# Two score passes of a graph kernel: local numbers by one-partition rows and a spreading matmul in place of broadcast transfers

## The chip, the core and the metric

The program runs on one of the eight cores of a Trainium2 chip. The metric is the device time of one execution in microseconds (us), as a median over runs. The core has a matrix engine (TensorE, in the profile PE, and PEld for its weight loads), a vector engine (DVE), a scalar engine (ACT), GpSimd (POOL) and a sync engine (SP) that issues transfers. SBUF is the working memory with 128 partitions, PSUM the memory that PE writes to, and DRAM lies outside the core. Each engine runs its own instruction list in order; semaphores join the lists.

## The reference

The reference normalises x (2500 nodes, 512 channels) and adds three branches; only the first matters here. It is a graph attention of two layers over 40000 edges, which are sorted by their target node:

```python
q = (x @ Wq[l] + bq[l]).reshape(N, H, D)      # N = 2500, H = 8, D = 64
k = (x @ Wk[l] + bk[l]).reshape(N, H, D)
v = (x @ Wv[l] + bv[l]).reshape(N, H, D)
a = (q[dst] * k[src]).sum(-1) * scale          # one score per edge and head
amax = jax.ops.segment_max(a, dst, num_segments=N)
e = jnp.exp(a - amax[dst])
alpha = e / (segment_sum(e, dst)[dst] + 1e-16)
x = segment_sum(alpha[:, :, None] * v[src], dst).reshape(N, C) + (x @ Ws[l] + bs[l]) + enc
```

An MLP, a slice-attention branch and a gated feed-forward layer follow. The change touches only the line `a = (q[dst] * k[src])`.

## The kernel before, in words

The program runs in stages, with a barrier between them: constants and edge indices, then for each of the two layers a projection (q, k, v) and `edge_attention`, then the slice attention, the node MLP and the feed-forward layer. `edge_attention` has two passes. The first, called the score pass here, makes the scores; the second, the value pass, sums the weighted values. A softmax step lies between them.

The sorted edges are cut into 313 edge tiles of 128. The 2500 nodes are 20 node tiles of 128, and an edge tile that reaches over the border of two node tiles is used twice, so a pass has USED = 332 slots, each one edge tile against one node tile. Four slots are a batch; a score pass has BATCHES = 83 batches. For one batch:

- **The key rows.** GpSimd fetches the 128 rows k[src] of an edge tile with one indirect transfer (`gather`, L1242 to L1250, 256 KB each) into a ring of 32 tiles. A gather waits until the third gather before it has landed (`FLIGHT = 3`), and until DVE has used up old ring entries (L1256, at most some 12 tiles ahead of the slot count).
- **The query rows.** q[dst] is a matmul with a one-hot matrix: for each slot, row p of the one-hot tile `hotT` has a one in each column whose edge has local target p. It needs the local target numbers of 512 edges (one batch) in every partition. They lie in DRAM as `local_rows` (332 rows of 128 bf16 numbers). SP brings eight rows at a time, two batches, to all 128 partitions (L1224, a broadcast transfer of 256 KB into one of two buffers `rows_at`). ACT makes |row - p| (`apart`, L1383) and max(0, 1 - that) (`hotT`, L1389, two buffers).
- **The product.** PE multiplies one slot's 128 columns of `hotT` with the node tile's q, in two parts, into one of four PSUM banks `psQ` (L1427: 8 matmuls per batch, each with its weight load). DVE multiplies the bank with the gathered k rows (L1292, four per batch) and sums over 64 channels for each head (L1276, one per batch, placed between the second and third multiply of the next batch).

What sets the order: all lists are written out in full, with no loop. PE begins each batch with `node_tiles` (L1138: a load of four node tile numbers into registers and eight register instructions), waits for `hotT_ready`, and before each slot's matmuls waits until DVE has used that bank for the batch before (`multiplied`, L1425). ACT's second step of batch j waits until PE is through with batch j - 2 (L1387). DVE waits for a whole batch of key tiles at once (`k_arrived`, L1286), a count that SP raises tile by tile after each landing (`arrive`, L1214 to L1216). So SP's list has two jobs in one order: for each block k of eight slots it waits until the buffer is free, issues the row transfer, and then passes on eight landings:

```python
if k >= 2:
    sp.wait_ge(hotT_ready, (k - 1) * (PER_ROWS // B))
sp.dma_start(rows_at[k % 2]..., T["local_rows"][...].partition_broadcast(P)).then_inc(rows_in[k % 2], 16)
if k:
    for t in range((k - 1) * PER_ROWS, ...):
        arrive(t, k_arrived)
```

The four PSUM banks of `psA` belong to the value pass and are not used in the score pass.

Of the kernel before, what the change touches and what calls it, by code (L numbers as in the profile page):

```python
# [14 lines left out]
P = 128  # L15
# [34 lines left out]
BF16 = mybir.dt.bfloat16  # L50
# [3 lines left out]
ACT = mybir.ActivationFunctionType  # L54
# [1081 lines left out]
def node_tiles(nc, engine, T, slot, n):  # L1136

    return nc.values_load_multi_w_load_instructions(T["tile_of"][0:1, bass.ds(slot, n)], engines=[engine.engine],  # L1138
                                                    min_val=0, max_val=NT - 1)[1]
# [8 lines left out]
def edge_attention(nc, a, T, layer, k_dram, v_dram, agg_dram, q_space, y_space, scores):  # L1148


    with ExitStack() as stack:
        m = Memory(nc, stack, f"edge{layer}")
        B, R = 4, 8
        AB = 4
        BATCHES = USED // B
        PER_ROWS = 8
# [13 lines left out]
        cut += 2 * row_bytes  # L1170
        hotT_rows = m.sb("hotT", [P, 2, B * P], F32R)
        hotT = [hotT_rows[:, k, :] for k in range(2)]
        apart = y_space[:, cut:cut + B * P].bitcast(BF16).rearrange("p (k e) -> p k e", k=2)

        pair = y_space[0:H, 0:4 * CH * CH].rearrange("p (a b) -> p a b", a=2 * CH)
# [11 lines left out]

        psQ = [m.ps(f"psQ{i}", [P, C]) for i in range(B)]
        psA = m.ps("psA", [P, 2, 2, C])
        pst = [psQ[i][:].rearrange("p (k e) -> p k e", e=P) for i in range(2)]  # L1190
        pse, psb = psQ[2][0:H, 0:2 * CH], psQ[2][:, 2 * CH:4 * CH]
        wt = psQ[3][:, 0:16 * H].rearrange("p (s u h) -> p s u h", s=2, h=H)
# [1 line left out]

        landed = [m.sem(f"landed{u}") for u in range(NB)]
        rows_in = [m.sem(f"rows_in{half}") for half in range(2)]
        started, hotT_ready, queried, multiplied, reduced, distant, padded = (
            m.sem(x) for x in ("started", "hotT_ready", "queried", "multiplied", "reduced", "distant", "padded"))
        nearby, turned, in_rows, steps, ends_done, ends_in, best_done, best_out, ready, exped, returned, stored = (
            m.sem(x) for x in ("nearby", "turned", "in_rows", "steps", "ends_done", "ends_in", "best_done", "best_out",  # L1200
                               "ready", "exped", "returned", "stored"))
# [9 lines left out]
        with nc.Block() as block:  # L1211
            @block.sync
            def _(sp):
                def arrive(n, signal):  # L1214
                    sp.wait_ge(landed[(n + 1) % NB], n // NB * 16 + 16 if (n + 1) % NB else (n + 1) // NB * 16)
                    sp.sem_inc(signal, 1)  # L1216

                BLOCKS = -(-USED // PER_ROWS)
                for k in range(BLOCKS):
                    n = min(PER_ROWS, USED - k * PER_ROWS)  # L1220
                    if k >= 2:

                        sp.wait_ge(hotT_ready, (k - 1) * (PER_ROWS // B))
                    sp.dma_start(rows_at[k % 2][:, 0:n * P].rearrange("p (u e) -> p u e", u=n),  # L1224
                                 T["local_rows"][k * PER_ROWS:k * PER_ROWS + n, :].partition_broadcast(P)
                                 ).then_inc(rows_in[k % 2], 16)
                    if k == 2:
                        sp.dma_start(masks[:], T["mask_rows"]).then_inc(masks_in, 16)
                    if k:
                        for t in range((k - 1) * PER_ROWS, min(k * PER_ROWS, ET) if k < BLOCKS - 1 else ET):  # L1230
                            arrive(t, k_arrived)

                sp.wait_ge(stored, len(parts))
                sp.sem_inc(v_arrived, V_FIRST - 1)
                for t in range(ET):
                    arrive(ET + t, v_arrived)
# [30 lines left out]

            @block.vector
            def _(vec):
                vec.memset(scores[:, USED * H:], 0.0).then_inc(padded, 1)  # L1270

                def reduce(j):
# [104 lines left out]
            @block.scalar  # L1377
            def _(act):
                for j in range(BATCHES):
                    k, at = divmod(j * B, PER_ROWS)  # L1380
                    if at == 0:
                        act.wait_ge(rows_in[k % 2], k // 2 * 16 + 16)
                    act.activation(apart[:, j % 2, :], rows_at[k % 2][:, at * P:at * P + B * P], ACT.Abs,  # L1383
                                   bias=T["minus_part"][:, 0:1]).then_inc(distant, 1)
                    if j >= 2:

                        act.wait_ge(queried, j * B - B)  # L1387
                    act.wait_ge(distant, j + 1)
                    act.activation(hotT[j % 2], apart[:, j % 2, :], ACT.Relu, bias=1.0, scale=-1.0  # L1389
                                   ).then_inc(hotT_ready, 1)  # L1390
                act.wait_ge(reduced, BATCHES)
                act.wait_ge(padded, 1)
                for n, (g, k) in enumerate(parts):
                    act.copy(near[:, g:g + k, :].rearrange("p k (c h) -> p k c h", c=CH), by_g[:, g:g + k]
                             ).then_inc(nearby, 1)
                for n, (g, k) in enumerate(parts):
                    act.wait_ge(ready, n + 1)
                    act.activation(rows[:, g * P:(g + k) * P], rows[:, g * P:(g + k) * P], ACT.Exp,
                                   scale=float(D) ** -0.5).then_inc(exped, 1)
                act.wait_ge(blank, 1)  # L1400
                act.sem_inc(evicted, 2)
                for d in range(NT):
                    full = act.value_load(T["full_at"][0:1, d:d + 1], min_val=1, max_val=SLOTS + 1)

                    act.wait_ge(summed, full if d < NT - 1 else USED + 1)
                    if d >= AB:

                        act.wait_ge(agg_out[d % AB], d // AB * 16)
                    for e, (lo, hi) in enumerate(halves):
                        act.copy(agg[:, d % AB, lo:hi], psA[:, d % 2, e, 0:hi - lo]).then_inc(kept, 1)  # L1410
                    act.wait_ge(kept, 2 * d + 2)
                    act.copy(psA[:, d % 2, :, 0:C // 2 + H], zeros).then_inc(evicted, 1)
                    act.dma_start(agg_dram[d * P:(d + 1) * P, :], agg[:, d % AB, :]).then_inc(agg_out[d % AB], 16)
                for b in range(AB):
                    act.wait_ge(agg_out[b], 16 * (NT // AB))

            @block.tensor
            def _(pe):
                for j in range(BATCHES):
                    tiles = node_tiles(nc, pe, T, j * B, B)  # L1420
                    pe.wait_ge(hotT_ready, j + 1)
                    for i in range(B):
                        if j:

                            pe.wait_ge(multiplied, j * B + i - B + 1)  # L1425
                        for k in (1, 0):
                            last = pe.matmul(psQ[i][:], hotT[j % 2][:, i * P:(i + 1) * P],  # L1427
                                             one(qp[:, k, bass.ds(tiles[i], 1), :]), start=(k == 1), stop=(k == 0))
                        last.then_inc(queried, 1)
# [11 lines left out]
                for bank in range(2):  # L1441
                    for e in range(2):
                        last = pe.matmul(psA[:, bank, e, 0:C // 2 + H], T["ident"][:], zeros[:, e, :], start=True,
                                         stop=True)
# [1063 lines left out]
```

## Time and profile before

| what | value |
|---|---|
| time, median of 3 runs | 3630.15 us (3601.65 to 3630.74) |
| profiled execution: its own time, its span | 3637.52 us, 3635.8 us |
| busy share of the span: PE, PEld, DVE, ACT, POOL | 74%, 53%, 62%, 23%, 45% |
| score pass of layer 0, of layer 1 | about 345 to 858 us, about 1650 to 2163 us |
| value pass of layer 0 | about 903 to 1370 us |
| mean granted PE clock over the span | 0.814 of full speed |

The shares are means over stages with different limits, so a change of the score passes is read from these two stretches alone. The chain of work that ended last reaches back only into the last stages, and does not show them. "Issue" as the cause of a wait means that no other engine's work ended just before: it can be the engine's own register instructions, a wait for a count that SP passes on, or instructions that come late.

### The profile page before, as it was taken

The numbers are of one execution on the slowest core, as the hardware profiler recorded it, in microseconds if no ns is written. First come the engines' busy times: TensorE is split into PE (matmuls) and PEld (weight loads), VectorE is DVE, ScalarE is ACT, GpSimd is POOL, SyncE is SP. The second block draws the span as 40 slices with busy tenths as digits, with TensorE's granted clock in tenths as the row PEclk, the third lists the DMA queues.
The fourth block names the chain that finished last, engine by engine and source line by source line (L and its number), as shares of the span: only waits on it lengthen the run. The fifth ranks groups of instructions, "written<-read, shape, count | busy, mean of one in ns | idle before, by whom it ended". The sixth has DMA issues, their size and how long they took to land. (4 is left out here: it accounts for less than half of the span.)

```text
span 3635.8 us, 43407 instructions
## 1 busy us (share of the span) xinstructions
PE 2693.9 (74%) x9706; PEld 1943.9 (53%) x9706; DVE 2239.2 (62%) x3502; ACT 824.5 (23%) x1638; POOL 1620.4 (45%) x1559
## 2 busy tenths in 40 slices
PE   2998666564776778996666546777778699969999
PEld 1786333332555556883333324555556576747776
DVE  5664787687555556445778766554546544557655
ACT  0453222121000002002222210000015332326544
POOL 0101566663455660105666653566523234425544
PEclk7999566665888888996666667888888899979999
DMA  2564666663456664436666653566643233251000
GB/s 74 197 206 164 209 202 202 194 191 103 140 169 177 185 190 147 139 125 192 196 204 198 203 158 91 170 173 180 181 155 128 82 122 109 104 184 58 35 35 34
DMA packets 227764, 545.94 MB, mean 150 GB/s; under 512 B 31912, under 2 KB 49938, under 8 KB 227166
## 3 DMA queue, kind: packets, MB, share of 16 engines
q0 software_dynamic: 100160, 328.28, 31.2%
q1 hardware_dynamic: 110110, 183.50, 15.1%
q10 hardware_dynamic: 17280, 31.63, 2.3%
q8 instruction: 94, 1.54, 0.2%
q14 instruction: 120, 0.98, 0.1%
HBM read 461.41 MB, written 81.88 MB: 149 GB/s over the span
## 5 line engine op out<-in xcount | busy, mean ns | idle before, releaser
L1427 PE MATMUL edge_psQ<-layer_q_space,edge_hotT 128*128 x1328 | 619.3, 607 | 407.1 <-issue 269.2
L1472 PE MATMUL edge_psA<-layer_q_space 128*128 128x256 f32 (+1 forms) x2656 | 730.0, 435 | 254.5 <-issue 170.8
L1248 POOL DMA_INDIRECT edge_ring<-v_rows,edges_src x626 | 591.8, 945 | 498.6 <-DVE layer_q_space L1370 273.1
L1472 PEld LDWEIGHTS edge_psA<-layer_q_space 128*128 128x128 f32 x2656 | 554.5, 216 | 429.8 <-issue 340.9
L1248 POOL DMA_INDIRECT edge_ring<-k_rows,edges_src x626 | 592.1, 946 | 406.8 <-issue 163.7
L1427 PEld LDWEIGHTS edge_psQ<-layer_q_space,edge_hotT 128*128 128x128 f32 x1328 | 342.3, 282 | 684.0 <-issue 637.4
L1292 DVE TENSOR_TENSOR layer_y_space<-edge_psQ,edge_ring 128x512 f32<-128x512 f32 x664 | 423.7, 683 | 254.8 <-issue 139.4
L106 PE MATMUL proj_psP<-proj_w,proj_xT 128*128 128x512 f32 x1920 | 471.2, 403 | 13.4 <-DVE proj_w L886 4.8
L106 PEld LDWEIGHTS proj_psP<-proj_w,proj_xT 128*128 128x128 f32 x1920 | 362.1, 191 | 100.2 <-DVE proj_w L886 5.7
L1370 DVE TENSOR_TENSOR layer_q_space<-edge_ring,edge_psQ 128x512 f32<-128x512 f32 x664 | 410.5, 679 | 0.0
L1360 DVE TENSOR_TENSOR layer_q_space<-edge_psQ,edges_local 128x512 f32<-128x512 f32 x166 | 114.4, 689 | 438.7 <-PE edge_psA L1472 235.4
L1276 DVE TENSOR_REDUCE layer_scores<-layer_y_space 128x32 f32<-128x2048 f32 x166 | 377.8, 2276 | 0.1
L2381 POOL TENSOR_TENSOR ffn_sums<-ffn_sums 128x512 f32<-128x512 f32 x110 | 173.1, 1573 | 199.3 <-DVE ffn_sums L2411 199.3
L1410 ACT COPY layer_q_space<-edge_psA 128x256 f32<-128x256 f32 x80 | 26.1, 378 | 942.4 <-PE edge_psA L1472 482.0
L1389 ACT ACTIVATE edge_hotT<-layer_y_space 128x512 fp32r<-128x512 bf16 x166 | 104.6, 630 | 498.7 <-PE edge_psQ L1427 295.7
L1383 ACT ACTIVATE layer_y_space<-layer_y_space,kept_minus_part 128x512 bf16<-128x512 bf16 x166 | 118.2, 712 | 275.9 <-DMA layer_y_space<-local_rows 241.7
L2411 DVE SCALAR_TENSOR_TENSOR ffn_sums<-ffn_psP,kept_means,ffn_sums 128x512 f32<-128x512 f32 x220 | 154.3, 741 | 16.7 <-PE ffn_psP L2305 16.7
L2350 ACT ACTIVATE ffn_sums<-ffn_psP,kept_means 128x512 f32<-128x512 f32 x220 | 139.5, 685 | 79.3 <-PE ffn_psP L2305 77.8
L106 PE MATMUL ffn_psO<-ffn_downT,ffn_hT 128*128 128x512 f32 x660 | 153.2, 391 | 0.0
L106 PEld LDWEIGHTS ffn_psO<-ffn_downT,ffn_hT 128*128 128x128 f32 x660 | 123.0, 188 | 25.2
L106 PE MATMUL mlp_psO<-mlp_w,mlp_hT 128*128 128x512 f32 x480 | 128.8, 426 | 9.1 <-POOL mlp_hT L1757 6.6
L1133 POOL TENSOR_TENSOR proj_enc<-proj_enc,proj_bias 128x512 f32<-128x512 f32 x20 | 27.1, 1356 | 234.4 <-DMA proj_enc<-xn_rows 234.4
(287 smaller groups left out, 2814.0 us busy)
## 6 DMA issues: line engine op xcount, KB each, us to landing
layer_y_space<-local_rows SPq DMA_DIRECT2D x82, 256.0 KB
agg_rows<-layer_q_space ACTq DMA_DIRECT2D x40, 260.0 KB
base_rows<-proj_enc SPq DMA_DIRECT2D x40, 256.0 KB
k_rows<-proj_out ACTq DMA_DIRECT2D x40, 256.0 KB
v_rows<-proj_out ACTq DMA_DIRECT2D x40, 256.0 KB
edge_ring<-k_rows,edges_src POOLq DMA_INDIRECT x626
edge_ring<-v_rows,edges_src POOLq DMA_INDIRECT x626
ffn_downT<-down_rows SPq DMA_DIRECT2D x11, 512.0 KB
```

What stands on the lines that cost most here:

```text
L106: last = pe.matmul(out, left[i], right[j], start=start and n == 0, stop=stop and n == 2)
L1248: pool.indirect_dma_start(ring[:, (n + 1) % NB, :], None, rows, bass.IndirectOffsetOnAxis(ap=T["src"][:, t:t + 1], axis=0)).then_inc(lande ...
L1276: vec.tensor_reduce(scores[:, j * B * H:(j + 1) * B * H], prod[:, at:at + B, :].rearrange("p i (h d) -> p i h d", h=H), AX.X, ALU.add).the ...
L1292: vec.tensor_tensor(prod[:, s % (2 * B), :], psQ[i][:], one(ring[:, bass.ds(arrived[i] % NB, 1), :]), ALU.mult).then_inc(multiplied, 1)
L1360: vec.tensor_tensor(hot[:, s % R:s % R + B, :], lane.unsqueeze(1).to_broadcast([P, B, P]), local[:, s:s + B].unsqueeze(2).to_broadcast([P, ...
L1370: vec.tensor_tensor(wv[:, s % R, 0:C].rearrange("p (h d) -> p h d", h=H), ring[:, bass.ds(arrived[s % B] % NB, 1), :].rearrange("p o (h d) ...
L1383: act.activation(apart[:, j % 2, :], rows_at[k % 2][:, at * P:at * P + B * P], ACT.Abs, bias=T["minus_part"][:, 0:1]).then_inc(distant, 1)
L1427: last = pe.matmul(psQ[i][:], hotT[j % 2][:, i * P:(i + 1) * P], one(qp[:, k, bass.ds(tiles[i], 1), :]), start=(k == 1), stop=(k == 0))
L1472: last = pe.matmul(psA[:, bass.ds(d % 2, 1), e, 0:hi - lo].rearrange("p o w -> p (o w)"), hot[:, s % R, :], wv[:, s % R, lo:hi], start=Fal ...
L2350: act.activation(sums[:, f % 2, j, k, :], psP[k][:], ACT.Copy, scale=W["means"][:, j, f * KC + k:f * KC + k + 1]).then_inc(scaled, 1)
L2381: pool.tensor_tensor(sums[:, f % 2, j, 0, :], sums[:, f % 2, j, 0, :], sums[:, f % 2, j, 1, :], ALU.add).then_inc(summed, 1)
L2411: vec.scalar_tensor_tensor(out=half, in0=psP[k][:], scalar=W["means"][:, j, f * KC + k:f * KC + k + 1], in1=half, op0=ALU.mult, op1=ALU.ad ...
```

## The change

SP brings each block of rows to one partition, and no longer to 128. PE spreads them: a matmul with a 1 x 128 row of ones as weights and the 1 x 512 numbers of a batch as moving data gives the same numbers in 128 partitions, in a PSUM bank. The two banks `psB` that it uses are a part of `psA`. ACT's first step reads the bank instead of `rows_at`, so it waits for PE (`spread`) and not for the transfer (`rows_in`). PE issues the spreading matmul of batch j + 1 ahead of batch j's own work, and those of batches 0 and 1 at the start. SP reuses a row buffer as soon as PE has spread it.

```diff
+        ones = m.sb("ones", [1, P], BF16)
+        built = m.sem("built")
+        psB = [psA[:, 1, i, :] for i in range(2)]
...
-                        sp.wait_ge(hotT_ready, (k - 1) * (PER_ROWS // B))
-                    sp.dma_start(rows_at[k % 2][:, 0:n * P].rearrange("p (u e) -> p u e", u=n),
-                                 T["local_rows"][k * PER_ROWS:k * PER_ROWS + n, :].partition_broadcast(P)
+                        sp.wait_ge(spread, (k - 1) * (PER_ROWS // B))
+                    sp.dma_start(rows_at[k % 2][0:1, 0:n * P].rearrange("p (u e) -> p u e", u=n),
+                                 T["local_rows"][k * PER_ROWS:k * PER_ROWS + n, :].rearrange("(p u) e -> p u e", p=1)
...
+                vec.memset(ones[:], 1.0).then_inc(built, 1)
...
-                    k, at = divmod(j * B, PER_ROWS)
-                    if at == 0:
-                        act.wait_ge(rows_in[k % 2], k // 2 * 16 + 16)
-                    act.activation(apart[:, j % 2, :], rows_at[k % 2][:, at * P:at * P + B * P], ACT.Abs,
+                    act.wait_ge(spread, j + 1)
+                    act.activation(apart[:, j % 2, :], psB[j % 2], ACT.Abs,
...
+                def spread_row(j):
+                    k, at = divmod(j * B, PER_ROWS)
+                    if at == 0:
+                        pe.wait_ge(rows_in[k % 2], k // 2 * 16 + 16)
+                    if j >= 2:
+                        pe.wait_ge(distant, j - 1)
+                    pe.matmul(psB[j % 2], ones[:], rows_at[k % 2][0:1, at * P:at * P + B * P], start=True, stop=True
+                              ).then_inc(spread, 1)
+                pe.wait_ge(built, 1)
+                spread_row(0)
                 for j in range(BATCHES):
+                    if j + 1 < BATCHES:
+                        spread_row(j + 1)
                     tiles = node_tiles(nc, pe, T, j * B, B)
                     pe.wait_ge(hotT_ready, j + 1)
```

On PE, at the border of two batches in a score pass, the list before reads as follows. The last matmul of a batch is followed at once by the load of the node tile numbers and the eight register instructions (ISA).

```order
L1427 ISA
L1427 MATMUL edge_psQ<-layer_q_space,edge_hotT 128x512
L1138 TENSOR_LOAD edges_numbers
L1138 ISA x8
L1427 ISA
L1427 MATMUL edge_psQ<-layer_q_space,edge_hotT 128x512
```

At the same border of the changed list (L1443 is the old L1427) one matmul into `psA` stands between the last matmul of a batch and the load.

```order
L1443 ISA
L1443 MATMUL edge_psQ<-layer_q_space,edge_hotT 128x512
L1428 MATMUL edge_psA<-layer_y_space,edge_ones 128x512
L1138 TENSOR_LOAD edges_numbers
L1138 ISA x8
L1443 ISA
L1443 MATMUL edge_psQ<-layer_q_space,edge_hotT 128x512
```

Nothing else of PE's batch has moved; the new row comes once per batch, and twice ahead of the first.

On SP, the transfers of one score pass keep their number, their place among the landings and the one transfer of the masks (used after the pass) behind the third; only their shape differs.

```order
-L1224 DMA layer_y_space<-local_rows 128x1024 x3
-L1228 DMA edge_masks<-mask_rows 128x8066
-L1224 DMA layer_y_space<-local_rows 128x1024 x38
-L1224 DMA layer_y_space<-local_rows 128x512
+L1227 DMA layer_y_space<-local_rows 1x1024 x3
+L1231 DMA edge_masks<-mask_rows 128x8066
+L1227 DMA layer_y_space<-local_rows 1x1024 x38
+L1227 DMA layer_y_space<-local_rows 1x512
```

A block of 256 KB written becomes 2 KB; what moved is only the wait ahead of each, from `hotT_ready` to `spread`.

## Rows read from the trace of the kernel before

**Rows 1.** Busy time by stretch: score pass and value pass of layer 0.

```profile
core 0: us, PE busy (x) PEld busy (x) DVE busy (x) ACT busy (x) POOL busy (x), PEclk, DMA share, GB/s
345.00:858.00 513.00, 314.59 (x664) 174.60 (x664) 386.72 (x416) 106.19 (x166) 323.28 (x342) 0.61 0.67 200
...
903.00:1370.00 467.00, 341.75 (x1237) 258.95 (x1238) 250.47 (x508) 21.35 (x51) 265.64 (x281) 0.85 0.58 168
```

**Rows 2.** Groups by line, 340 to 860 us: busy, mean ns, idle before, releasers.

```profile
L1427 PE MATMUL edge_psQ<-layer_q_space,edge_hotT 128*128 x664 | 314.6, 616 | 198.3 <-issue 119.2 <-DVE layer_y_space L1292 55.2 <-ACT edge_hotT L1389 23.1
L1248 POOL DMA_INDIRECT edge_ring<-k_rows,edges_src x313 | 296.0, 946 | 207.0 <-issue 82.8 <-DMA edge_ring<-k_rows,edges_src 59.6 <-DVE layer_y_space L1292 33.5
L1292 DVE TENSOR_TENSOR layer_y_space<-edge_psQ,edge_ring 128x512 f32<-128x512 f32 x332 | 211.9, 683 | 125.6 <-issue 68.5 <-PE edge_psQ L1427 49.0 <-SPq L1216 7.6
L1383 ACT ACTIVATE layer_y_space<-layer_y_space,kept_minus_part 128x512 bf16<-128x512 bf16 x83 | 59.1, 712 | 104.0 <-DMA layer_y_space<-local_rows 88.7 <-issue 15.3
```

**Rows 3.** Timeline, 530 to 541 us: start, us, engine, [idle before, its releaser].

```profile
534.78 0.94 POOL L1248 DMA_INDIRECT edge_ring<-k_rows,edges_src  x1 [1.64 <-DMA edge_ring<-k_rows,edges_src]
536.03 0.95 POOL L1248 DMA_INDIRECT edge_ring<-k_rows,edges_src  x1 [0.30 <-issue]
...
534.80 1.29 DVE L1292 TENSOR_TENSOR layer_y_space<-edge_psQ,edge_ring 128x512 f32<-128x512 f32 x2 [1.74 <-issue]
...
534.88 0.72 ACT L1383 ACTIVATE layer_y_space<-layer_y_space,kept_minus_part 128x512 bf16<-128x512 bf16 x1 [4.66 <-DMA layer_y_space<-local_rows]
...
530.68 0.32 SPq L1224 DMA_DIRECT2D layer_y_space<-local_rows  x1
```

**Rows 4.** Timeline of DVE, then of PE, 685 to 701 us.

```profile
686.76 2.28 DVE L1276 TENSOR_REDUCE layer_scores<-layer_y_space 128x32 f32<-128x2048 f32 x1
691.35 2.28 DVE L1276 TENSOR_REDUCE layer_scores<-layer_y_space 128x32 f32<-128x2048 f32 x1
...
692.30 1.20 PE L1427 MATMUL edge_psQ<-layer_q_space,edge_hotT 128*128 x4 [0.72 <-ACT edge_hotT L1389]
696.89 4.14 PE L1427 MATMUL edge_psQ<-layer_q_space,edge_hotT 128*128 x8 [0.56 <-issue]
```

**Rows 5.** DVE's reduces (L1276) by stretch: us, busy (count), PEclk, DMA, GB/s.

```profile
372.00:467.00 95.00, 37.42 (x17) 0.52 0.67 201
490.00:560.00 70.00, 30.09 (x14) 0.71 0.69 202
560.00:858.00 298.00, 110.98 (x49) 0.63 0.66 196
...
1676.00:1732.00 56.00, 22.75 (x10) 0.56 0.70 206
1785.00:1880.00 95.00, 38.68 (x17) 0.60 0.67 199
1880.00:2163.00 283.00, 102.40 (x45) 0.66 0.66 195
```

**Rows 6.** PE timeline, 655 to 682 us; last its waits (us, times, longest).

```profile
663.22 4.64 PE L1427 MATMUL edge_psQ<-layer_q_space,edge_hotT 128*128 x8 [5.88 <-issue]
674.72 5.48 PE L1427 MATMUL edge_psQ<-layer_q_space,edge_hotT 128*128 x12 [6.86 <-issue]
...
PE edge_psQ L1427 <- issue: 269.2, 165, 9.0
```

**Rows 7.** PE's L1138 in three stretches: ns min/median/max, first and last start us.

```profile
L1138 PEldq FUSED_REGOPS  x7: 21/696/702, 658.7 to 673.6; - x7
...
L1138 PEldq FUSED_REGOPS  x20: 146/148/151, 676.2 to 696.4; - x20
...
L1138 PEldq FUSED_REGOPS  x310: 2/146/1397, 906.1 to 1369.8; - x155
```

**Rows 8.** The page: the row transfers, and an ACT step that reads PSUM.

```profile
layer_y_space<-local_rows SPq DMA_DIRECT2D x82, 256.0 KB
L2350 ACT ACTIVATE ffn_sums<-ffn_psP,kept_means 128x512 f32<-128x512 f32 x220 | 139.5, 685 | 79.3 <-PE ffn_psP L2305 77.8
```

More of the change, by code:

```diff
@@ L1196, in edge_attention @@
         rows_in = [m.sem(f"rows_in{half}") for half in range(2)]
-        started, hotT_ready, queried, multiplied, reduced, distant, padded = (
-            m.sem(x) for x in ("started", "hotT_ready", "queried", "multiplied", "reduced", "distant", "padded"))
+        started, spread, hotT_ready, queried, multiplied, reduced, distant, padded = (
+            m.sem(x) for x in ("started", "spread", "hotT_ready", "queried", "multiplied", "reduced", "distant", "padded"))
         nearby, turned, in_rows, steps, ends_done, ends_in, best_done, best_out, ready, exped, returned, stored = (
```

## The prediction

> **What bounds the kernel now.** I first read the busy time by stretch. A score pass takes about 513 us; PE is busy for 315 us of it, DVE for 387 us (neighbouring instructions overlap in this sum) and POOL for 323 us, and transfers hold 0.67 of the engines that move data, at 200 GB/s [rows 1]. No engine is full, so the bound is a chain of waits. The reader should see two chains there.
>
> The first is the **gathers**. POOL issues one in 0.95 us, and with the ordinary gap of 0.30 us behind it one starts every 1.25 us [rows 3]; 313 of them would take 391 us. Over the pass POOL is idle another 59.6 us waiting for landings, and 33.5 us waiting for DVE to free the ring [rows 2]. The timeline shows where the first of these come from: SP issues a broadcast of local numbers at 530.68, ACT sees it land at 534.88 (4.2 us later), and inside that window one gather lands late: POOL waits 1.64 us for it until 534.78 and DVE, at 534.80, ends a gap of 1.74 us [rows 3]. DVE's gap is put down to "issue", but it ends 20 ns after POOL's wait for a landing, so it is a wait for key rows. A broadcast moves 256 KB, and there are 82 of this size [rows 8], one for every eight slots. It writes as much as one gather.
>
> The second is the **compute chain**, DVE behind PE. When nothing is late, DVE's reduces start 4.59 us apart (686.76, 691.35), so a batch costs at least 4.58 us [rows 4], and 83 batches 380 us. When counted by stretch, the batches are slower: in layer 0 5.6 us (17 in 95 us), 5.0 us (14 in 70), and then 6.1 us (49 in 298); in layer 1 5.6 us, 5.6 us and 6.3 us (10 in 56, 17 in 95, 45 in 283) [rows 5]. The early stretches hold the waits for key rows. In the late ones another thing is slow: PE stands idle for 5.88 and 6.86 us before two batches, with nothing ended just before [rows 6]. In that stretch its register instructions take 0.70 us each (median 696 ns) where they take 0.15 us (148 ns) in the next [rows 7]. So PE's own instructions come late there, and DVE waits for PE. PE's idle time of this kind is 269.2 us in 165 gaps over both layers [rows 6]; an ordinary gap is about 0.56 us [rows 4], which makes 92 us, so some **175 us** are such stalls.
>
> **The change, part by part.**
>
> *Broadcasts go.* 256 KB per block becomes 2 KB. What it frees lies only in the early stretches, since late key rows are not what DVE waits for in the others. The early stretches hold 17 + 14 + 10 + 17 = 58 batches in 95 + 70 + 56 + 95 = 316 us [rows 5]. Gathers at their undisturbed pace feed a batch in 4 x 1.25 = 5.0 us [rows 3], which makes 290 us. **Gain: 26 us.** Bounds: 0, if the gathers' landings are late for other reasons; and 50 us, if the chain then runs at 4.58 us (266 us), which it can where a slot uses an edge tile a second time. I take the pace of the gathers, as they must still be issued one by one. POOL's wait for DVE (33.5 us a pass [rows 2]) shows that the late stretches won't take up faster gathers: the ring is full there.
>
> *Spreading matmul.* 83 per layer are added. Matmuls of 512 columns follow each other in 0.30 us at the faster clock (four in 1.20) and 0.52 us where the grant is the lower (eight in 4.14) [rows 4]. The granted clock over the pass is 0.61 [rows 1], a mix of the two levels. I price the new matmul at 0.52 us; that only one partition holds data makes its 512 columns no fewer. Its place is behind the last matmul of a batch, where PE otherwise idles about 0.56 us [rows 4] while its list loads the tile numbers. The load comes behind it in the list, but needs nothing from it. So nearly all of it is covered by this gap. If the cover were gone, it would cost 0.52 x 94 = 49 us in the 94 late batches, which run at PE's pace. I take a tenth, **5 us**; bounds 0 and 49 us.
>
> *More code on PE.* A batch is now 33 instructions: one load, eight register instructions, eight ISA, eight matmuls with their weight loads. The new matmul adds two, and in every second batch a wait of its own: some 8%. If stalls grow with the length of the list, 8% of 175 us are **+13 us**. Bounds: 0, if the place of the stalls only shifts, and 26 us, if twice as much falls on stretches that wait for nothing else. The Trainium skill, page "Runtime: NRT & Kernel Launch", section "Instruction fetch mechanics", says that code is refilled in blocks of 256 instructions while the one before runs, and that crossing into a new block is mostly hidden. By that rule the term would be 0 and the sum 13 us lower. The trace here speaks against it, with 0.70 us per instruction [rows 7], so the term stands.
>
> *ACT.* Its first step reads PSUM, not SBUF: 712 ns before [rows 2], 685 ns for a 128 x 512 step from PSUM elsewhere [rows 8]. ACT waited 88.7 us for broadcasts in the pass, but PE waited for ACT only 23.1 us, much of it at the start [rows 2]. The new path for batch j is spread, first step, second step, 0.52 + 0.7 + 0.63 us, and PE issues the spread a whole batch (over 4.58 us) ahead. Cost 0, hidden by that batch; if the cover went, up to 1.9 us a batch would show.
>
> *SP and the new wait on PE.* PE now waits for the row block ahead of every second batch, and what is queued behind that wait is the batch's eight matmuls, for which DVE waits. SP issues block k once edge tile 8k - 9 has landed, the last tile of batch 2k - 3. If DVE was waiting for that tile, it needs 4.58 us for the batch, and PE ends batch 2k - 2 about 1 us later; only then does PE come to the wait. That is some 5.5 us after the landing. A 256 KB block took 4.2 us from issue to use [rows 3], a 2 KB block should take no longer, so the wait is met. Cost 0; per us that it came later, 41 blocks x 2 layers are 82 us. SP's list is otherwise unchanged, and `spread` rises no later than `hotT_ready` did. POOL's queue is not touched. The `ones` memset is one short DVE step at the start of a pass.
>
> *Sum:* -26 + 5 + 13 = **-8 us**, against the profiled execution's own 3637.5 us: 3629.5 us. The median shown is 7.4 us below that execution, so I predict **3622 us** as a median. With all bounds it reaches from -50 to +75 us (3580 to 3705 us).
>
> **Rivals.**
>
> A. *Relief reaches PE's late code.* If the stalls come from crowded transfers, a block of 256 KB less helps there too. Half of 175 us would go: -26 - 88 + 5 = -109, 3521 us. For it: they appear when gathers run. Against it: in the value pass, which has no row transfers and less traffic (0.58 share, 168 GB/s [rows 1]), single register instructions still take up to 1.4 us [rows 7].
>
> B. *PE's instructions become the bound (slower).* If in the late stretches it is the rate at which PE gets its list, and not single stalls, that sets 6.1 to 6.3 us a batch, 8% more list costs 8% of 581 us, +46 us. If the early stretches, freed of their waits, fall under the same limit, the gain of 26 us goes as well: 3630 + 46 = 3676 us, and with 8% of both passes whole (1026 us) 3712 us. It decides once the list needs more than the 5.0 us per batch at which keys come. For it: the stretches with no wait for keys are the slowest [rows 5]. Against it: between stalls runs at 4.58 us a batch stand [rows 4], with the same list.
>
> C. *The spread is not covered.* -26 + 49 + 13 = +36: 3666 us. For it: the lower clock leaves PE hardly any slack in a batch, eight matmuls in 4.14 and a gap of 0.56 us [rows 4]. Against it: that gap is as long as the new matmul.
>
> D. *The broadcasts are not what delays the gathers.* Then nothing is freed: +18, 3648 us. Against it is the pair of rows at 534.8 us [rows 3].
>
> **How the numbers follow.** Forecast 0.47, A 0.13, B 0.20, C 0.10, D 0.10. A measurement of this kernel can't tell a change under about 1% (36 us) from none, so faster means under 3594 us, slower over 3666 us. The forecast's own range is 3585 to 3650 us; a fifth of it lies under 3594 (0.09), which with A gives 0.22 faster. B and a part of C (0.03) make 0.23 slower, and 0.55 are left for no change. The range of 3560 to 3690 us leaves out A (0.13) and the far end of B (0.06).
>
> **What the profile after should show.** Reduces in the stretches 372 to 467 and 1785 to 1880 about 5.0 us apart; POOL's wait for landings well under 59.6 us a pass; ACT's first step released by PE, with no wait over 2 us in the steady part; the transfer share of the pass down from 0.67; the late stretches still at 6 us or more a batch with PE idle "on issue". The forecast is wrong if PE waits for the row transfer at every second batch, if the number of PE's long idle times changes by more than a quarter, or if PE has no gap left at a batch's border and DVE waits for PE there.

## The result and the profile after

The changed kernel takes 3655.07 us (median of 11 runs, 3645.96 to 3663.55), the kernel before beside it 3626.66 us (11 runs, 3601.65 to 3638.97): +28.4 us, a ratio of 1.0087, 95% interval 1.0063 to 1.0111. So it is slower, by a little under 1%. The two profiled executions are only 9.1 us apart (3646.6 and 3637.52 us): one lies under its median, the other over it. From first to last reduce, the two score passes took 495.4 and 498.9 us before and 511.9 and 512.2 us after, 30 us more; the value passes, whose code is the same, took 15 us less.

The score pass of layer 0, then the value pass, by busy time, after (columns as in [rows 1]):

```profile
core 0: us, PE busy (x) PEld busy (x) DVE busy (x) ACT busy (x) POOL busy (x), PEclk, DMA share, GB/s
345.00:872.00 527.00, 335.28 (x747) 169.47 (x747) 386.76 (x415) 109.27 (x166) 324.14 (x343) 0.67 0.61 175
912.00:1379.00 467.00, 356.58 (x1254) 261.40 (x1255) 254.79 (x517) 21.35 (x51) 265.54 (x281) 0.84 0.59 168
```

The transfers fell from 0.67 to 0.61, as the change intends, and the granted clock rose from 0.61 to 0.67 [rows 1], yet the pass needs 14 us more. Where they went stands in the groups of the same pass, 340 to 875 us, which answer to [rows 2]:

```profile
L1443 PE MATMUL edge_psQ<-layer_q_space,edge_hotT 128*128 x664 | 300.9, 582 | 187.3 <-issue 130.5 <-DVE layer_y_space L1296 41.6 <-ACT edge_hotT L1391 11.8
L1251 POOL DMA_INDIRECT edge_ring<-k_rows,edges_src x313 | 296.1, 946 | 213.8 <-issue 81.7 <-DVE layer_y_space L1296 69.7 <-DMA edge_ring<-k_rows,edges_src 31.3
L1296 DVE TENSOR_TENSOR layer_y_space<-edge_psQ,edge_ring 128x512 f32<-128x512 f32 x332 | 212.4, 683 | 140.6 <-PE edge_psQ L1443 61.0 <-issue 44.7 <-DMA gate_rows<-proj_mag 20.3
L1428 PE MATMUL edge_psA<-layer_y_space,edge_ones 1*128 1x512 bf16 x83 | 40.7, 493 | 4.9 <-DMA layer_y_space<-local_rows 4.5 <-issue 0.4
```

POOL's wait for landings halved (59.6 to 31.3 us), and its wait for DVE, the full ring, doubled (33.5 to 69.7). DVE lost 24 us of its "issue" gaps, in which it had waited for keys (68.5 to 44.7), and waits 12 us more for PE (49.0 to 61.0). Another 20.3 us are put down to `gate_rows`, a transfer of another stage. That transfer uses the semaphore on which PE counts its products here (`queried`), and each of these gaps ends less than 0.3 us after that count rose, so they are waits for PE too. DVE's multiplies over both passes, before and after, and PE's wait after:

```profile
L1292 DVE TENSOR_TENSOR layer_y_space<-edge_psQ,edge_ring 128x512 f32<-128x512 f32 x664 | 423.7, 683 | 254.8 <-issue 139.4 <-PE edge_psQ L1427 83.6 <-SPq L1216 27.9
...
L1296 DVE TENSOR_TENSOR layer_y_space<-edge_psQ,edge_ring 128x512 f32<-128x512 f32 x664 | 424.2, 682 | 283.1 <-PE edge_psQ L1443 131.0 <-issue 90.4 <-DMA gate_rows<-proj_mag 46.2
...
PE edge_psQ L1443 <- issue: 265.5, 177, 12.1
```

DVE idles 28.3 us more: its waits for PE grew from 83.6 to 177.2 us (131.0 + 46.2), and those on "issue" fell from 139.4 to 90.4. PE's own idle time on "issue" ahead of its products did not grow (269.2 us [rows 6], now 265.5). It moved, as the pace below shows. Ahead of the spreads PE idles 8.8 us for row transfers, in two waits at the passes' starts, and 1.3 us on "issue". DVE's reduces by stretch show where the pace was lost, against [rows 5]:

```profile
372.00:467.00 95.00, 33.75 (x15) 0.66 0.61 174
490.00:560.00 70.00, 25.02 (x11) 0.70 0.61 174
560.00:870.00 310.00, 116.02 (x51) 0.67 0.61 172
1690.00:1785.00 95.00, 31.85 (x14) 0.62 0.59 168
1785.00:1880.00 95.00, 36.40 (x16) 0.66 0.62 173
1880.00:2183.00 303.00, 111.47 (x49) 0.67 0.60 171
```

Before, the early stretches ran at 5.0 to 5.6 us a batch and the late ones at 6.1 to 6.3. Now all run at 5.9 to 6.8 us (95 / 15, 70 / 11, 310 / 51, 95 / 14, 95 / 16, 303 / 49). The early stretches have taken on the late ones' trouble. Of PE's register instructions of L1138 in the early stretches of [rows 5], 4 of 218 took over 0.4 us before, and 18 of 195 after; over both passes they are as many as before (62 and 60 of 640). PE's timeline at 414 us, and its register instructions in 416.5 to 426 and in 428 to 440 us (ns min/median/max):

```profile
416.77 0.42 PE L1428 MATMUL edge_psA<-layer_y_space,edge_ones 1*128 1x512 bf16 x1
421.95 0.77 PE L1443 MATMUL edge_psQ<-layer_q_space,edge_hotT 128*128 x1 [4.76 <-issue]
...
428.15 0.60 PE L1428 MATMUL edge_psA<-layer_y_space,edge_ones 1*128 1x512 bf16 x1
429.35 1.22 PE L1443 MATMUL edge_psQ<-layer_q_space,edge_hotT 128*128 x2 [0.60 <-issue]
...
L1138 PEldq FUSED_REGOPS  x3: 4/700/711, 416.2 to 420.5; - x3
...
L1138 PEldq FUSED_REGOPS  x12: 146/148/151, 428.0 to 437.4; - x12
```

Behind the first spread PE idles 4.76 us, while a register instruction takes 0.70 us; behind a spread 11 us later the gap is 0.60 us, and they take 0.15 us. DVE's register instructions are late with them: two took 0.70 us at 418 to 420 us. Before, this was a matter of the late stretches above all [rows 7].

The transfers that bring PE its code are not what PE waits for. The traces have a queue of 16 KB "instruction" transfers, one for about every 256 recorded instructions of PE, 22 in the two passes after. Five of them fall into one of PE's 29 idle times of over 2 us on "issue", or within 0.5 us of one; these stretches take 18% of the time, so about four would by chance. Before, it is 1 of 21.

### The profile page after: what moved, and what is told of

Read it like the earlier page. It is cut to its first block and busy times, and to the rows that moved or that the text cites. A ratio compares the mean times of both kernels' runs of the same rounds, so it can differ in the third digit from the quotient of the medians.

```text
span 3644.8 us, 43825 instructions
## 1 busy us (share of the span) xinstructions
PE 2746.8 (75%) x9872; PEld 1926.6 (53%) x9872; DVE 2242.0 (62%) x3504; ACT 829.8 (23%) x1638; POOL 1619.1 (44%) x1559
## 5 line engine op out<-in xcount | busy, mean ns | idle before, releaser
L1443 PE MATMUL edge_psQ<-layer_q_space,edge_hotT 128*128 x1328 | 601.9, 583 | 373.1 <-issue 265.5
L1488 PEld LDWEIGHTS edge_psA<-layer_q_space 128*128 128x128 f32 x2656 | 543.8, 213 | 425.9 <-issue 345.1
L1443 PEld LDWEIGHTS edge_psQ<-layer_q_space,edge_hotT 128*128 128x128 f32 x1328 | 324.7, 266 | 621.5 <-issue 581.9
L1296 DVE TENSOR_TENSOR layer_y_space<-edge_psQ,edge_ring 128x512 f32<-128x512 f32 x664 | 424.2, 682 | 283.1 <-PE edge_psQ L1443 131.0
L1385 ACT ACTIVATE layer_y_space<-edge_psA,kept_minus_part 128x512 bf16<-128x512 f32 x166 | 114.0, 687 | 796.5 <-PE edge_psA L1428 361.2
L106 PEld LDWEIGHTS ffn_psO<-ffn_downT,ffn_hT 128*128 128x128 f32 x660 | 123.0, 188 | 25.2
L2321 PE MATMUL ffn_psP<-ffn_yT,ffn_gateT 128*128 128x512 f32 x440 | 122.5, 408 | 9.2 <-DVE ffn_sums L2427 7.1
```

What stands on the lines that cost most here:

```text
L106: last = pe.matmul(out, left[i], right[j], start=start and n == 0, stop=stop and n == 2)
L1296: vec.tensor_tensor(prod[:, s % (2 * B), :], psQ[i][:], one(ring[:, bass.ds(arrived[i] % NB, 1), :]), ALU.mult).then_inc(multiplied, 1)
L1488: last = pe.matmul(psA[:, bass.ds(d % 2, 1), e, 0:hi - lo].rearrange("p o w -> p (o w)"), hot[:, s % R, :], wv[:, s % R, lo:hi], start=Fal ...
L2321: last = pe.matmul(psP[k][:], w[:, k, f * P:(f + 1) * P], yT[:, part, k, :], start=(part == 1), stop=(part == 0))
```

## The experiments

Each group of runs had the kernel before beside it on its chip (medians 3656, 3601, 3615, 3656 and 3611 us), so groups are compared by ratios to it, with their 95% intervals. Microseconds are differences of medians inside a group.

**The two halves alone.** Run 1 adds PE's work and none of the rest. Run 2 leaves out the traffic and changes no instruction of PE, DVE and ACT; from the third row block on its one-hots are not those of the slots.

```diff
 for j in range(BATCHES):                                  # run 1
+    pe.matmul(psA[:, 1, j % 2, :], ones[:], blanks[:], start=True, stop=True)
     tiles = node_tiles(nc, pe, T, j * B, B)
-    sp.dma_start(rows_at[k % 2][:, ...], ... .partition_broadcast(P))     # run 2, k >= 2
+    sp.dma_start(rows_at[k % 2][0:1, ...], ... .rearrange("(p u) e -> p u e", p=1))
```

Run 1. 

> The kernel before, with one extra matmul of 512 columns on PE at each batch border of the two score passes, at the place of the spread; it reads constants, writes a PSUM bank that nobody reads and waits for nothing. The broadcasts stay. Theory P (PE's longer list of instructions costs the time, and in the change it took back what the missing broadcasts gave): the stretches whose pace PE sets get slower, those that wait for key rows don't; +13 to +46 us against the kernel before, no less than the change itself cost (+28 us). Rival Q (it is the new waits and hand-overs between PE, ACT and SP that cost the time): no such waits here, 0 us within +-10.

Run 2. 

> The kernel before, with row blocks 2 to 41 of each score pass sent as 2 KB to one partition in place of 256 KB to all; the other partitions keep the numbers of the first two blocks, so the one-hots behind block 1 are not those of the slots. PE, ACT and DVE do the same instructions. This is the missing traffic alone. Theory P, and the sum of the prediction: the early stretches lose their waits for key rows, -26 us (0 to -50). Rival D (broadcasts don't delay what counts): 0 us within +-10. Rival R (PE's late instructions come in as soon as the waits for keys go, with no more instructions on PE than before): POOL's waits for landings fall as in the change, but the early stretches don't get faster, and the time is 0 to +15 us.

Run 1 took 1.0003 (0.9978 to 1.0029), run 2 1.0109 (1.0073 to 1.0146). One more matmul and weight load a batch beside the broadcasts cost nothing, within 11 us, and theory P falls for them. To leave out the traffic, which was to bring 26 us, costs 29 us by itself (40 us by the ratio), more than any of the three theories allowed.

Run 2 was made again beside the changed kernel (runs 9 and 10), with two more: run 11 keeps the broadcasts under the changed kernel (issued eight arrivals earlier in SP's list), and run 12 is run 2 with a pause in the gathers:

```diff
-                        old = n - FLIGHT
+                        old = n - (2 if n < ET and n % 8 == 0 else FLIGHT)
```

Run 9. 

> The changed kernel as it is, for the same chip and the same runs of the kernel before as the next three. All theories: +20 to +45 us against the kernel before.

Run 10. 

> The kernel before with the row blocks from the third on sent as 2 KB to one partition (the one-hots behind them are not those of the slots), run once more beside the changed kernel. Theory M (the missing traffic is the whole cost): as much over the kernel before as the changed kernel is, within 10 us. Theory Q (the spread and the hand-overs are part of it): at least 12 us apart from the changed kernel.

Run 11. 

> The changed kernel with the 256 KB broadcasts kept, and each issued eight arrivals earlier in SP's list, so that PE does not wait for it as it did in the earlier run with the broadcasts kept (83.9 us of idle time ahead of the spread). What is left of the change is the spread, PE's longer list and the hand-overs. Theory M: the kernel before within 12 us. Theory Q: +15 to +35 us over the kernel before.

Run 12. 

> The kernel before with 2 KB row blocks as above, and only two gathers in flight at every eighth one, which puts back a pause of some 1.2 us in the keys where a broadcast made one, without traffic. PE, ACT and DVE do what they do in the kernel before. Theory M1 (the pause is what keeps PE's and DVE's instructions from coming late): 20 to 40 us under the run without the pause, so the kernel before within 12 us. Theory M2 (the traffic itself, not the pause): within 10 us of the run without the pause.

Run 9 took 1.014 (1.0089 to 1.0192), run 10 1.017 (1.0118 to 1.0222), 8 us apart: the missing traffic alone costs as much as the whole change. Run 11 took 1.005 (1.0017 to 1.0083), 18 us, as rival Q said and theory M did not: with the broadcasts kept, the spread and its hand-overs cost something too, and PE still idled 28.0 us for rows there. The two do not add up, as 18 and 54 us alone became 46 us together. Run 12 took 0.9957 (0.9922 to 0.9992), 74 us under run 10, where theory M1 gave 20 to 40. Its pause is 1.2 us: POOL's wait for key landings rose from 67.6 to 164.1 us over 2 x 39 pauses. The groups of run 10, and then of run 12, for both passes, with the reduces of layer 0 last:

```profile
L1432 PE MATMUL edge_psQ<-layer_q_space,edge_hotT 128*128 x1328 | 596.5, 585 | 475.5 <-issue 340.5 <-DVE layer_y_space L1297 80.4 <-ACT edge_hotT L1394 53.7
L1297 DVE TENSOR_TENSOR layer_y_space<-edge_psQ,edge_ring 128x512 f32<-128x512 f32 x664 | 422.5, 684 | 303.6 <-PE edge_psQ L1432 186.7 <-issue 86.4 <-SPq L1216 25.3
L1281 DVE TENSOR_REDUCE layer_scores<-layer_y_space x83: 2274/2278/2286, 360.7 to 879.7; 128x32 f32<-128x2048 f32 x83
```

```profile
L1432 PE MATMUL edge_psQ<-layer_q_space,edge_hotT 128*128 x1328 | 616.6, 617 | 362.9 <-DVE layer_y_space L1297 158.6 <-issue 123.0 <-ACT edge_hotT L1394 80.8
L1297 DVE TENSOR_TENSOR layer_y_space<-edge_psQ,edge_ring 128x512 f32<-128x512 f32 x664 | 425.2, 684 | 207.8 <-issue 181.2 <-SPq L1216 20.4 <-PE edge_psQ L1432 4.6
L1281 DVE TENSOR_REDUCE layer_scores<-layer_y_space x83: 2273/2276/2286, 359.6 to 834.3; 128x32 f32<-128x2048 f32 x83
```

With the same instructions, PE's idle time on "issue" falls from 340.5 to 123.0 us, and DVE's wait for PE from 186.7 to 4.6. DVE now waits for keys ("issue", 181.2 us), and a batch takes (834.3 - 359.6) / 82 = 5.8 us instead of 6.3. Of PE's register instructions of L1138, 72 of 640 took over 0.4 us in run 10, and 2 in run 12. So a pause does by itself what the broadcasts did, and more.

**Pause or backlog.** Run 15 has no pause, but lets fewer keys run ahead; run 14 has the pause and the broadcasts:

```diff
-                        pool.wait_ge(multiplied, t - NB + NT + 1)
+                        pool.wait_ge(multiplied, t - 6)            # run 15
```

Run 15. 

> The kernel before with 2 KB row blocks from the third on (one-hots behind them are not those of the slots), no pause, but gather t waits until slot t - 6 is multiplied, not t - 11: keys run at most six ahead, as many as in the paced runs. Theory B (it is the backlog of keys ahead of DVE that goes with late instructions): as the paced run without traffic, 10 to 20 us under the kernel before. Theory M1 (it is the pause in the transfers): as without the pause, 45 to 70 us over it, or slower.

Run 14. 

> The kernel before, broadcasts kept, with the same pause at every eighth gather of the score pass. Theory M1: late instructions go here too, but the keys now wait for broadcast and pause both: -10 to +15 us against the kernel before. If the pause alone were the gain and the broadcasts harmless, it would be 15 us or more faster, like the run without the broadcasts.

Run 15 took 1.0109 (1.0077 to 1.014): it is not the backlog. Run 14 took 1.005 (1.0026 to 1.0075), 20 us and so a little over what M1 allowed: none of the 640 register instructions is late, but DVE's "issue" gaps, its waits for keys, are 188.1 us (139.4 before), so two pauses are one too many. Not tried was the same delay spread evenly over the gathers, so it is not shown that it takes a pause and not just a slower stream. In run 15, as in run 10, PE is late and DVE waits for it:

```profile
PE edge_psQ L1432 <- issue: 307.1, 170, 12.1
...
DVE layer_y_space L1297 <- PE edge_psQ L1432: 155.5, 48, 12.3
```

**Shorter lists.** Runs 3 and 4 leave two range checks per node tile number out of PE's list in the score pass; runs 7 and 8 also leave out those of three of the four arrival numbers on DVE.

```diff
-                                                    min_val=0, max_val=NT - 1)[1]
+                                                    min_val=0, max_val=NT - 1,
+                                                    skip_runtime_bounds_check_because=lean)[1]
```

Run 3. 

> The changed kernel, with the two range checks of each of the four tile numbers left out of PE's list in the score pass: eight instructions a batch fewer, 35 become 27. Theory P (the rate at which PE gets its list sets the pace): eight of 35 is 23 per cent of the list, the stalls of PE shrink by as much or more, -40 us against the changed kernel (-20 to -80), so 3575 to 3635 us. Rival Q (hand-overs): nothing changes in them, so within 10 us of the changed kernel.

Run 4. 

> The kernel before, with the same eight range checks a batch left out of PE's list in the score pass. Theory P: -20 to -60 us here as well, and the changed kernel with the shorter list (run beside this) is then the faster of the two by the 26 us of the missing broadcasts, since the list no longer takes them back. Rival Q: 0 us, and the change costs 28 us with the short list too.

Run 7. 

> The kernel before, with the range checks of the tile numbers left out on PE as in the earlier run, and on DVE those of three of the four arrival numbers of a batch (the one that is waited on keeps its check): DVE's list in the score pass falls from 18 instructions a batch to 14. With PE's list short, DVE's own late instructions made up to 100 us of a pass. Theory L (late instructions go with the length of the list): -30 to -120 us against the kernel before, and DVE's waits for keys grow. Rival (late instructions come at a fixed rhythm whatever the length of the list): like the run with PE's checks left out alone, -22 us +-12.

Run 8. 

> The changed kernel with the same checks left out on PE and DVE. Theory L: once neither engine's instructions come late, the early keys are worth what the prediction gave them, and this is 20 to 45 us under the kernel before with the same checks left out. Rival M2 (without the traffic of the broadcasts the instructions come later, whatever the list): still 15 to 30 us slower than that kernel.

To the kernel before, run 3 took 1.0012 (0.9988 to 1.0036) and run 4 0.994 (0.9908 to 0.9971); run 8 1.0052 (1.0021 to 1.0082) and run 7 0.998 (0.9954 to 1.0007). The first half of theory P holds, as the shorter list of run 4 is worth 28 us (22 by the ratio). But the change costs 0.7% with the short lists as well, so the second half falls. Most of the late instructions do leave PE: its number load, which took up to 709 ns in the changed kernel, takes at most 516 in run 3, its idle time on "issue" falls from 130.5 to 82.3 us, and it waits for DVE instead.

```profile
L1138 PEldq TENSOR_LOAD <-edges_numbers x83: 327/331/516, 347.2 to 855.7; - x83
...
L1444 PE MATMUL edge_psQ<-layer_q_space,edge_hotT 128*128 x664 | 299.8, 586 | 184.8 <-DVE layer_y_space L1297 100.5 <-issue 82.3 <-ACT edge_hotT L1392 1.1
L1297 DVE TENSOR_TENSOR layer_y_space<-edge_psQ,edge_ring 128x512 f32<-128x512 f32 x332 | 210.0, 681 | 137.8 <-DMA gate_rows<-proj_mag 85.2 <-issue 29.5 <-PE edge_psQ L1444 19.1
```

The 85.2 us put down to `gate_rows` are again waits that end with PE's product count. In both passes DVE so waits 202.1 us for PE (57.5 + 144.6), although by PE's records, whose ends are modelled, the products of the `gate_rows` waits end 5 to 14 us earlier. So the count comes late there; why, the runs do not show. The expectation of run 7 had taken these gaps for late instructions of DVE; run 7, 2 us under the kernel before, is no faster than run 4 and missed both its theories.

**The change with a pause.** Runs 5 and 6 were first attempts: run 5 keeps the broadcasts at their old place in SP's list, run 6 puts the pause into the changed kernel.

Run 5. 

> The changed kernel, PE's spread, ACT's reading of PSUM and SP's waits as they are, but each row block still goes to all 128 partitions (256 KB), of which PE uses the first. So it is the change without the removal of the traffic. Theory M (leaving the broadcasts out is what costs, as the run with rows to one partition said): it runs like the kernel before, within +-12 us, and 20 to 30 us under the changed kernel. Rival Q (the new hand-overs and the spread cost it): as slow as the changed kernel or slower, +28 to +45 us against the kernel before.

Run 6. 

> The changed kernel, with POOL allowed two gathers in flight, not three, at every eighth gather of the score pass, so that keys come about as far apart as the broadcasts made them come (some 1.2 us more per eight), without any traffic. Theory M1 (what helps in the kernel before is the pause itself, in which PE and DVE wait for keys and their instructions catch up): 15 to 30 us under the changed kernel, like the kernel before. Theory M2 (it is not the pace of the keys, but the traffic): no gain, 0 to +20 us against the changed kernel.

They took 1.0065 (1.0041 to 1.0088) and 1.0059 (1.003 to 1.0087), 27 and 22 us, outside what theories M and M1 gave. They tell little, since PE idled 83.9 and 116.7 us for row transfers. The line of the spread in run 6, PE and its weight loads together:

```profile
  DMA layer_y_space<-local_rows: 242.1, 80
```

When keys are late, SP, which passes them on in the same list, issues the next row block late. In run 13 each row block is issued eight arrivals earlier; run 16 pauses in the value pass too (`n % 8 == 0` without `n < ET`).

Run 13. 

> The changed kernel with two gathers in flight, not three, at every eighth gather of the score pass, and with SP's row transfers (2 KB, as changed) issued eight arrivals earlier, so that PE does not wait for them when keys come late (it did, 116.7 us, in the earlier paced run). Theory M1 (the pause keeps PE's and DVE's instructions from coming late): as the unchanged PE with the same pause, 10 to 25 us under the kernel before, 55 us or more under the changed kernel. Rival Q (the spread still costs, as in the run with early broadcasts, +18 us): 0 to +20 us against the kernel before.

Run 16. 

> As the changed kernel with pause and early rows, with the pause at every eighth gather of the value pass as well. Theory M1: register instructions come late there too, so another 5 to 30 us under the run with the pause in the score pass alone. Rival: the value pass waits for other things, and the pause costs it up to 40 x 2 x 1.2 = 96 us.

Run 13 took 0.9979 (0.9959 to 1.0), which is neither theory's figure, though the change's loss is gone. Run 16 took 0.9703 (0.9667 to 0.9738), 110 us under run 13, where M1 gave 5 to 30. In run 13 the pause works only in part: beside the spread and the longer list PE is still late, with 66 of 640 register instructions over 0.4 us.

```profile
PE edge_psQ L1447 <- issue: 178.0, 145, 10.0
DVE layer_y_space L1300 <- PE edge_psQ L1447: 91.9, 42, 10.2
```

The value pass, which the change does not touch, gains more. DVE's multiplies of layer 0, and its wait for PE, in run 13 and then in run 16:

```profile
L1378 DVE TENSOR_TENSOR layer_q_space<-edge_ring,edge_psQ x332: 673/678/683, 897.9 to 1387.3; 128x512 f32<-128x512 f32 x166
L1368 DVE TENSOR_TENSOR layer_q_space<-edge_psQ,edges_local 128x512 f32<-128x512 f32 x166 | 114.3, 689 | 449.3 <-PE edge_psA L1492 300.5 <-remote 132.1 <-issue 16.5
```

```profile
L1378 DVE TENSOR_TENSOR layer_q_space<-edge_ring,edge_psQ x332: 671/679/690, 879.8 to 1338.9; 128x512 f32<-128x512 f32 x166
L1368 DVE TENSOR_TENSOR layer_q_space<-edge_psQ,edges_local 128x512 f32<-128x512 f32 x166 | 114.1, 687 | 270.5 <-PE edge_psA L1492 189.9 <-remote 57.1 <-issue 23.4
```

It is 30 us shorter (489.4 to 459.1), and its granted clock is 0.91 of full speed instead of 0.85. The score passes of these two runs have the same code, and yet run 16's are 33 us shorter as well (together 950.0 instead of 982.9 us from first to last reduce), with 58 late register instructions; the runs do not say why. So a difference of some 30 us between two programs can come without any change in a pass's own code.

Last, the pair with all that helped: pause, early rows and PE's short list, with the change (run 17), and without it (run 18: the pause in the value pass alone).

Run 17. 

> The changed kernel with the pause at every eighth gather in both passes, SP's row transfers eight arrivals earlier, and the eight range checks a batch left out of PE's list in the score pass. Theory (the change pays once keys come with a pause and PE's list is short): the score passes lose PE's late instructions as well, 20 to 60 us under the run with the pause in both passes, so 0.95 to 0.965 of the kernel before. Rival (the pause is all there is to gain): within 15 us of that run, 0.97.

Run 18. 

> The kernel before, broadcasts kept and without a spread, with the eight range checks a batch left out of PE's list and the pause in the value pass alone, since in the score pass the broadcasts make one. Theory (the change pays there): 0.965 to 0.98 of the kernel before, 20 to 50 us over the run beside it. Rival (the change is worth nothing even then): within 12 us of the run beside it.

Run 17 took 3520.44 us, 0.9753 (0.9715 to 0.979), and run 18 3527.94 us, 0.9773 (0.9737 to 0.9809). Run 17 beats both kernels. The change is worth 7.5 us in it, which the rival allowed, and the 20 to 50 us of the theory are not there. PE idles 53.8 us for row transfers in it.

```profile
PE edge_psQ L1448 <- issue: 64.6, 80, 2.1
DVE layer_y_space L1301 <- PE edge_psQ L1448: 10.3, 5, 2.4
```

In run 17 PE no longer comes late, and hardly anything of DVE's waiting is for it.

## Why the prediction was wrong

The forecast was -8 us, and +28.4 us was measured: inside the range, but by its width and not by the mechanism. By its steps:

- **"Broadcasts go. Gain: 26 us"** is the step that failed. Its first half held: the landings' delay is the broadcasts' (POOL's wait for key landings 130.7 to 61.8 us in both passes), so rival D is out. The second half, that freed batches run at 5.0 us, did not: they run at 5.9 to 6.8 us, and the traffic's absence alone costs 29 and 54 us (runs 2 and 10). A wait for keys was priced as pure loss. DVE's waits on "issue" did fall, by 49 us, but its waits for PE grew by 94 (83.6 to 177.2). The waits for keys were also a pause, without which PE's instructions and counts come late, as run 12 shows.
- **"More code on PE, +13 us"** had the wrong lever. One matmul and weight load more are worth 0 beside the broadcasts (run 1), though eight register instructions fewer bring 28 us (run 4). PE's idle time on "issue" did not grow in the changed kernel (269.2 to 265.5 us), and it grew without any more code in run 10 (340.5), where the keys came without pause. The Trainium skill's rule (page "Runtime: NRT & Kernel Launch", section "Instruction fetch mechanics"), that crossing into a new code block is mostly hidden, would have put this term at 0; run 1 agrees with that figure. The prediction set the register instructions of 0.70 us against that rule. They are in the trace after too, but PE's long idle times do not fall on its code transfers, so they do not speak against it.
- **Spreading matmul**, 0.52 us and covered but for 5 us: it took 0.49 us, and run 1, where it waits for nothing, puts it at 0 within 11 us. Rival C is out; what run 11 leaves, 18 us, goes with the waits around it.
- **SP and the new wait**: right for this kernel, 8.8 us at the passes' start. Its cover is thin: when keys are late it is gone (PE idles 116.7 us in run 6). The eight arrivals' earlier issue brings it back in run 13 (9.1 us), but not wholly in run 17 (53.8 us).
- **ACT**: 687 ns a step, and it waits for PE as said; but single waits reached 12.1 us, because PE was late.
- **Rival B** came nearest, by its last clause, that the freed stretches fall under the late ones' limit. Its cause, the length of the list, was not it. Rival A had the sign of the link reversed: with less traffic PE idled more on "issue" (run 10), not less.

Open is why a pause in the gathers keeps instructions in time, and why it does so only in part beside the spread. Late register instructions do not give the time by themselves: run 1, as fast as the kernel before, has 29 of 197 in the early stretches and 6.3 us a batch there (316 / 50), with the broadcasts in place. What stays shown is that a pause wins back what the missing broadcasts cost (run 12 against run 10), that it takes no traffic (run 12), and that a smaller backlog does not do it (run 15). PE's list has a share of its own (run 4).

## What to carry to other kernels

Before a wait is priced as a gain, look at what the engines behind it do in stretches that have no such wait: if those are no faster, the wait covers something, and removing it exposes it. When register instructions of several engines slow down beside a stream of gathers, try a short pause in the stream (here one gather in eight with two instead of three in flight), and a shorter list. When a wait is put down to a transfer that the stage does not have, look which of the stage's own counts uses the same semaphore. An in-order engine that passes on arrivals should issue its next transfer ahead of them.

## What was not expected of the hardware

A pause of 1.2 us at every eighth gather takes 74 us off a kernel in which nothing else differs (run 12 against run 10), and with a pause in the value pass too 3% (run 16). Register instructions of 0.15 us take 0.70 us in phases. In run 10, the packets of the gathers fill 0.66 of the 16 engines' time within 2 us of PE's late ones, and 0.53 near the others; whether the one causes the other is not shown. The granted clock of the score pass rose from 0.61 to 0.67 of full speed, between the levels of 1.2 and 2.4 GHz, with PE busy for 335.28 of 527 us instead of 314.59 of 513; the pass got longer all the same.
